# A transformer block on one core: order of the input turn, engine of the modulation, size of a product, and slots of a store

### Which function is being tuned?

```python
# x: (2, 1024, 128), float32
mod = (silu(c) @ wmod).reshape(2, 6, 1, 128)
sa, ca, ga, sb, cb, gb = (mod[:, i] for i in range(6))
ga = (2 * (ga >= 0) - 1) * maximum(abs(ga), 0.25)      # gb alike
h = layernorm(x) * (1 + ca) + sa
x = x + ga * attention(h)      # 16 query heads, 4 key heads of 64, rope, alibi, softmax over 1024 keys, @ Wo
h = layernorm(x) * (1 + cb) + sb
x = x + gb * ffn(h)

def ffn(x):                    # two layers of:
    h = shift_token(x)         # second half of the features one token later
    q, k, v = split(h @ wqkv)  # 8 heads of 64
    q, k = rotary_xpos(l2norm(q) * qs, l2norm(k) * ks)
    x = x + local_attention(q, k, v) @ wo              # windows of 64 and the window before, masked softmax
    h = layernorm(shift_token(x)) * lg + lb
    a, g = split(h @ w1 + b1)
    return x + (a * gelu(g)) @ w2 + b2
```

### What was edited?

The pair slots become three, and the loads of the first three heads' queries are issued at three different steps. The gate rows are computed ahead of the first loop over tiles. The product with the inverses is made in four parts of 256 columns, at four key tiles. The three operations of the modulation go from VectorE to GpSimd. In an attention step TensorE's turn_x moves to the end, with other waits, and ScalarE's take_oT goes ahead of take_qkT, and take_hT to the end.

```diff
@@ -175,10 +175,10 @@
         with ExitStack() as ph:
             sb = sb_in(ph)
-            NBLK, VS = (H + KV) // 2, 4
+            NBLK, VS, PS = (H + KV) // 2, 4, 3
             v_sb = sb("v_sb", [P, VS, KW])
-            tH = sb("tH", [P, 2, NBLK, 2 * P], F32R)
-            tL = sb("tL", [P, 2, NBLK, 2 * P], F32R)
+            tH = sb("tH", [P, PS, NBLK, 2 * P], F32R)
+            tL = sb("tL", [P, PS, NBLK, 2 * P], F32R)
             w_sb = sb("w_sb", [P, QW + 2 * KW])
             rope = sb("rope_sb", [P, TB, 2, HD])
             wmod_sb = sb("wmod_sb", [P, 6 * D])
@@ -229,7 +229,7 @@
             low_done = sem("low_done")
-            t_out = [[sem(f"t_out{b}{s}") for s in range(2)] for b in range(B)]
+            t_out = [[sem(f"t_out{b}{s}") for s in range(PS)] for b in range(B)]
             v_out = [[sem(f"v_out{b}{s}") for s in range(VS)] for b in range(B)]
             def need_v_sent(eng, t):
@@ -237,16 +237,20 @@
                 if t >= VS:
                     eng.wait_ge(v_out[(t - VS) // TB][t % VS], 16 * ((t - VS) % TB // VS + 1))
+            def pairs_in(b, last):
+                return len([p for p in range(b * TB // 2, last + 1) if p % PS == last % PS])
             def need_pair_sent(eng, t):
-                pair = t // 2 - 2
+                pair = t // 2 - PS
                 if pair >= 0:
-                    eng.wait_ge(t_out[pair // (TB // 2)][pair % 2], 64 * (pair % (TB // 2) // 2 + 1))
+                    eng.wait_ge(t_out[pair // (TB // 2)][pair % PS], 64 * pairs_in(pair // (TB // 2), pair))
             def need_landed(eng, b):
-                for s in range(2):
-                    eng.wait_ge(t_out[b][s], 64 * (TB // 4))
+                for last in range((b + 1) * TB // 2 - PS, (b + 1) * TB // 2):
+                    eng.wait_ge(t_out[b][last % PS], 64 * pairs_in(b, last))
                 for s in range(VS):
                     eng.wait_ge(v_out[b][s], 16 * (TB // VS))
@@ -315,8 +319,8 @@
                         if t == TB + 1:
                             need_landed(sp, 0)
                             load_kv(sp, 0, 0)
-                            for i in range(3):
-                                load_qa(sp, i, i)
+                        if t in (TB + 1, TB + 3, TB + 5):
+                            load_qa(sp, (t - TB) // 2, (t - TB) // 2)
                     def store_pair(t, s):
                         if t % 2 == 0:
@@ -327,7 +331,7 @@
                             need(sp, done, NPT * (t + 1))
                             for d, blocks in ((qa_d, slice(0, H // 2)), (k_d, slice(H // 2, NBLK))):
                                 sp.dma_start(d[b, :, n, :, tiles, :].rearrange("j p t c -> p j (t c)"),
-                                             tensor[:, pair % 2, blocks, :].bitcast(F32)).then_inc(t_out[b][pair % 2], 16)
+                                             tensor[:, pair % PS, blocks, :].bitcast(F32)).then_inc(t_out[b][pair % PS], 16)
                     over_tiles([(first_heads, 3), (store_pair, 3), (store_v, 2)])
@@ -394,7 +398,7 @@
                             need_pair_sent(act, t)
                         for n in range(NPT):
                             need(act, tr_done, NPT * t + n + 1)
-                            act.activation(part(tH, t // 2 % 2, n, t), turned_part(n), ACT.Copy,
+                            act.activation(part(tH, t // 2 % PS, n, t), turned_part(n), ACT.Copy,
                                            scale=HD ** -0.5 if n < NPT - 1 else 1.0).then_inc(high_done, 1)
                     over_tiles([(modulate, 1), (ln_apply, 0), (take_v, 2), (high_parts, 3)])
@@ -418,7 +422,7 @@
                     dve.tensor_copy(cols[:, :, 0], mod_ps[:, 0, :]).then_inc(mod_step, 1)
                     dve.tensor_scalar(cols[:, :, 1], mod_ps[:, 1, :], 1.0, None, ALU.add).then_inc(mod_step, 1)
-                    def make_rows(b, s):
+                    def make_rows(b):
                         dve.wait_ge(mod_mm, 2 + b)
                         ps = banks(4 + b).rearrange("p (m d) -> p m d", d=D)
@@ -435,10 +439,6 @@
                         dve.tensor_copy(rows[:, b, 1, :], ps[:, 1, :]).then_inc(mod_step, 1)
                         dve.tensor_scalar(rows[:, b, 2, :], ps[:, 2, :], 1.0, None, ALU.add).then_inc(mod_step, 1)
-                    def first_rows(t, s):
-                        if t < B:
-                            make_rows(t, s)
                     def ln_stats(t):
                         s = t % 2
                         dve.bn_stats(bn[:, s, :], X[:, t, :]).then_inc(ln_step, 1)
@@ -476,19 +476,21 @@
                             need_pair_sent(dve, t)
                         for n in range(NPT):
                             need(dve, high_done, NPT * t + n + 1)
-                            dve.scalar_tensor_tensor(part(tL, t // 2 % 2, n, t), turned_part(n),
+                            dve.scalar_tensor_tensor(part(tL, t // 2 % PS, n, t), turned_part(n),
                                                      HD ** -0.5 if n < NPT - 1 else 1.0,
-                                                     part(tH, t // 2 % 2, n, t).bitcast(F32), ALU.mult, ALU.subtract)\
+                                                     part(tH, t // 2 % PS, n, t).bitcast(F32), ALU.mult, ALU.subtract)\
                                 .then_inc(low_done, 1)
                     dve.wait_ge(ld_x[0], 16)
                     for t in range(2):
                         ln_stats(t)
                     ln_shift(0)
+                    make_rows(0)
                     for t in range(2, TB):
                         ln_stats(t)
+                    make_rows(1)
                     ln_shift(1)
-                    over_tiles([(products, 2), (first_rows, 2), (low_parts, 3), (stats_ahead, 1)])
+                    over_tiles([(products, 2), (low_parts, 3), (stats_ahead, 1)])
                 @block.tensor
                 def _(pe):
@@ -498,14 +500,12 @@
                         last = pe.matmul(banks(7)[:, B * m:B * m + B], wmod_sb[:, m * D:(m + 1) * D],
                                          silu[:, :], start=True, stop=True)
                     last.then_inc(mod_mm, 1)
+                    pe.wait_ge(wide_done, B)
+                    for b in range(B):
+                        pe.matmul(banks(4 + b), silu_wide[:, b, :], wmod_sb[:, 2 * D:6 * D], start=True, stop=True)\
+                            .then_inc(mod_mm, 1)
                     pe.wait_ge(ld_ident, 16)
                     pe.wait_ge(mod_step, 2)
-                    def gate_rows(t, s):
-                        if t < B:
-                            pe.wait_ge(wide_done, B)
-                            pe.matmul(banks(4 + t), silu_wide[:, t, :], wmod_sb[:, 2 * D:6 * D], start=True, stop=True)\
-                                .then_inc(mod_mm, 1)
                     def x_transposed(t, s):
                         need(pe, xn_done, t + 1)
@@ -538,7 +538,7 @@
                                 last = pe.transpose(turned_part(n)[:, j, :], src, ident[:, :])
                             last.then_inc(tr_done, 1)
-                    over_tiles([(x_transposed, 1), (project, 2), (gate_rows, 2), (transposed, 3)])
+                    over_tiles([(x_transposed, 1), (project, 2), (transposed, 3)])
         fsb = sb_in(whole)
@@ -606,18 +606,18 @@
             need(pool, rstd_done, t)
             pool.tensor_tensor(rstd[:, t, :], var_eps[:, t, :], minus_half[:, 0:1], ALU.pow).then_inc(rstd_done, 1)
-        def modulate_out(dve, t):
+        def modulate_out(pool, t):
             s = t % 2
-            need(dve, rstd_done, t + 1)
-            need(dve, xf_done, t - 1)
-            dve.tensor_scalar(xn[:, s, :], X[:, t, :], mv[:, t, 0:1], rstd[:, t, :], ALU.subtract, ALU.mult)\
+            need(pool, rstd_done, t + 1)
+            need(pool, xf_done, t - 1)
+            pool.tensor_scalar(xn[:, s, :], X[:, t, :], mv[:, t, 0:1], rstd[:, t, :], ALU.subtract, ALU.mult)\
                 .then_inc(mod_step, 1)
-            dve.wait_ge(mod_step, 2 * t + 1)
-            dve.tensor_tensor(xn[:, s, :], xn[:, s, :], rows[:, t // TB, cbr, :], ALU.mult).then_inc(mod_step, 1)
-        def shifted_out(dve, t):
-            need(dve, mod_step, 2 * t + 2)
-            dve.tensor_tensor(XF[:, t, :], xn[:, t % 2, :], rows[:, t // TB, sbr, :], ALU.add).then_inc(xf_done, 1)
+            pool.wait_ge(mod_step, 2 * t + 1)
+            pool.tensor_tensor(xn[:, s, :], xn[:, s, :], rows[:, t // TB, cbr, :], ALU.mult).then_inc(mod_step, 1)
+        def shifted_out(pool, t):
+            need(pool, mod_step, 2 * t + 2)
+            pool.tensor_tensor(XF[:, t, :], xn[:, t % 2, :], rows[:, t // TB, sbr, :], ALU.add).then_inc(xf_done, 1)
         DQ = N // 4
         with ExitStack() as ph:
@@ -659,6 +659,7 @@
             inv_done = sem("inv_done")
             o_done = sem("o_done")
             NP, ND = len(POOL_SUMS), len(DVE_SUMS) - 1
+            QUARTERS = 4
             def scores(s):
@@ -694,7 +695,7 @@
```

(36 more changed lines are left out.)

### Where does the old version spend its time?

How to read it: one execution, slowest core, us unless ns; L and a number is a source line. 1 busy time by engine, 2 the same in 40 slices (tenths; PEclk the granted TensorE clock), 3 DMA queues, 4 the chain that set the end, 5 groups by cost and what they waited for, 6 DMA issues and landing times. The chain is left out here.

```text
span 1216.2 us, 23070 instructions
## 1 busy us (share of the span) xinstructions
PE 1091.9 (90%) x8352; PEld 666.1 (55%) x8352; DVE 902.6 (74%) x1584; ACT 638.2 (52%) x1000; POOL 685.9 (56%) x478
## 2 busy tenths in 40 slices
PE   5873799999999999999999999578899898999988
PEld 3552354554455545454544547446566795666678
DVE  6984776777777777777677744699998589888767
ACT  2442265656656665556565652145555555555554
POOL 3662156666667566665666665475555337555516
PEclk9996699999999999999999999789999999999999
DMA  8799412514325143152421100201111100111111
GB/s 245 252 246 341 103 39 59 113 37 100 72 49 114 38 107 71 41 114 50 101 71 36 45 19 26 72 18 29 31 24 37 25 2 18 30 30 31 31 26 34
DMA packets 83455, 89.02 MB, mean 73 GB/s; under 512 B 32740, under 2 KB 66064, under 8 KB 83344
## 3 DMA queue, kind: packets, MB, share of 16 engines
q1 hardware_dynamic: 83344, 87.55, 28.5%
HBM read 53.57 MB, written 24.25 MB: 64 GB/s over the span
## 5 line engine op out<-in xcount | busy, mean ns | idle before, releaser
L823 DVE CUSTOM_DVE_ANT_0 junk<-psum,alibi 128x1024 bf16<-128x1024 f32 x256 | 312.9, 1222 | 165.6 <-PE psum L888 158.3
L795 ACT ACTIVATE E<-psum,keybias_sb 128x1024 f32<-128x1024 f32 x256 | 274.8, 1112 | 190.2 <-PE psum L912 176.9
L732 POOL TENSOR_TENSOR xpos_sb<-xpos_sb,E 128x1024 f32<-128x1024 f32 x96 | 231.1, 2408 | 138.7 <-ACT E L795 134.3
L924 PE MATMUL psum<-E,V 128*64 128x512 f32 x1024 | 247.9, 605 | 0.0
L888 PE MATMUL psum<-KH,QH 64*128 64x512 f32 x512 | 121.2, 469 | 25.2 <-DVE M L823 20.0
L924 PEld LDWEIGHTS psum<-E,V 128*64 128x64 f32 x1024 | 62.1, 136 | 117.7 <-issue 111.7
L888 PEld LDWEIGHTS psum<-KH,QH 64*128 64x128 f32 x512 | 49.7, 190 | 119.2 <-DVE M L823 104.5
L736 POOL TENSOR_TENSOR xpos_sb<-xpos_sb 128x1024 f32<-128x1024 f32 x32 | 76.0, 2375 | 69.0 <-DVE xpos_sb L833 69.0
L912 PE MATMUL psum<-QH,KH 64*128 64x512 f32 x512 | 102.4, 396 | 0.7 <-DVE M L823 0.7
L912 PE MATMUL psum<-QL,KH 64*128 64x512 f32 x512 | 101.6, 392 | 0.0
L912 PE MATMUL psum<-QH,KL 64*128 64x512 f32 x512 | 101.5, 392 | 0.0
(11 more groups left out here) (145 smaller groups left out, 2143.8 us busy)
## 6 DMA issues: line engine op xcount, KB each, us to landing
QH<-qa_scratch SPq DMA_DIRECT2D x64, 256.0 KB, 4.7
qa_scratch<-tH SPq DMA_DIRECT2D x8, 1024.0 KB, 5.1
qa_scratch<-tL SPq DMA_DIRECT2D x8, 1024.0 KB, 7.4
QL<-qa_scratch SPq DMA_DIRECT2D x64, 128.0 KB, 4.8
XF<-inverse_scratch SPq DMA_DIRECT2D x32, 256.0 KB, 3.5
vp_att<-v_att SPq DMA_DIRECT2D x64, 128.0 KB, 2.3
KH<-k_scratch SPq DMA_DIRECT2D x16, 256.0 KB, 3.9
KL<-k_scratch SPq DMA_DIRECT2D x16, 256.0 KB, 5.1
```

Source lines behind the costliest of these rows:

```text
L732: pool.tensor_tensor(sum_p[:, s, :], first, E[:, k % 4, :], ALU.add)\
L795: act.activation(E[:, k % 4, :], scores(k % 2), ACT.Exp, bias=kb).then_inc(exp_done, 1)
L823: dve.tensor_tensor_reduce(junk[:, :], banks(max_bank(i, k), 2), alibi[:, s, :], -1.0, BIG, ALU.add, ALU.min, M[:, s, k:k + 1]).then_inc(m ...
L924: last = pe.matmul(banks(6 + i % 2)[HD * ch:HD * ch + HD, :], V[:, g, k, :], E[:, k % 4, ch * 512:(ch + 1) * 512], start=(k == 0), stop=(k ...
```

### How long did it take before?

| | |
|---|---|
| time, median of 3 runs | 1219.91 us |
| profiled execution | 1218.02 us, span 1216.2 us, granted clock 0.966 |
| busy: TensorE, VectorE, ScalarE, GpSimd | 1091.9, 902.6, 638.2, 685.9 us |
| first stage, 60 to 130 us | TensorE 40.47, VectorE 46.13, DMA share 0.90, 274 GB/s |
| loop over heads, 400 to 730 us | TensorE 323.30, VectorE 232.37, ScalarE 198.13, GpSimd 211.37 |
| local attention and MLP, 830 to 1000 us | TensorE 154.65, VectorE 142.74, ScalarE 92.69, GpSimd 81.22 |
| one attention step in the chain of waits | layer 0: 10.68 us (867.00 to 877.68); layer 1: 10.09 us (1047.16 to 1057.25) |

### What was expected?

Three stages bounded differently: ScalarE's wait for a stored pair slot, TensorE behind VectorE's maxima, and TensorE waiting for the weighted output. Terms 12 + 9 + 21 = 42 us, 1220 - 42 = 1178 us, range 1163 to 1194.

### What happened to the run time?

The edit saved 4.0% of the run time.

The changed kernel took 1169.16 us (median of 4 runs, 1168.54 to 1173.57), against 1219.97 us for the kernel before beside it: a ratio of 0.9599, 95% interval 0.9577 to 0.9621, or 51 us less. The forecast was 1178. The execution that was profiled, 1173.57 us with a span of 1171.8 us and a granted clock of 0.965, is the slowest of the four; the others had 0.971 to 0.974.

| moment, us | before | after | difference |
|---|---|---|---|
| head block starts (first alibi row on ScalarE) | 120.57 | 115.64 | -4.9 |
| output projection starts (first matmul) | 739.8 | 724.0 | -15.8 |
| first modulation | 778.3 | 761.6 | -16.7 |
| end of the span | 1216.2 | 1171.8 | -44.4 |

The account below looks back on a forecast made before the run.

Parts of the forecast that it names:

- Local attention, 21 us forecast: Local attention: TensorE's wait for the weighted output goes, VectorE drops modulation; steps of 9.6 us in both layers, about 21 us gained.
- 13 steps a layer: Local attention: the gain was counted as 13 x 1.1 plus 13 x 0.5, about 21 us.
- VectorE's relief: Local attention: VectorE drops modulation, whose first operation alone means 1.3 us; layer 0 steps counted at 13 x 1.1 us.
- The feared collision: Local attention: modulation on GpSimd collides with VectorE's normalise and delays the inverse norms, part of the slower case.
- way to the other side: Slower case, chance 0.03: collision and oT first add 1 us in 26 steps, stage one's stores move their wait; about 1225 us.
- Loop over heads, 9 us forecast: Loop over heads: quarter products fit VectorE's spare time; sixteen products cost TensorE about 1 us each at most; 9 us gained.
- the size of a quarter: Loop over heads: a quarter of the 3.36 us product, about 0.84 us, fits VectorE's spare 0.6 to 1.0 us per key tile.
- First stage, 12 us forecast: First stage: ScalarE's 15.59 us stand eased by third slot and moved loads, 11 us gained, plus 1 us from gate rows.
- part of the stall: First stage: DMA engines stay busy, so part of ScalarE's stall returns as a wait for the last stores; 11 us still gained.
- The gate rows, for which 1 us was counted: First stage: gate rows now delay the first products but no longer hold the first turns; 1 us gained.

### Why the forecast held, and where its steps were off

The forecast of 42 us less (1178 us, between 1163 and 1194) met 51 us less (1169.16 us). **The main cause is the local attention, where TensorE no longer waits in the middle of a step and VectorE no longer carries the modulation:** a step fell from 10.68 us (layer 0) and 10.09 us (layer 1) to 9.09, and the last block (local attention and MLP) from 437.9 to 410.2 us, 27.7 of the 44.4 us between the two traces. With the order of the step (TensorE's turn of the input and the order of ScalarE's copies) alone put back the kernel took 1193.41 us (ratio 0.9808 to the kernel before, where the changed one has 0.9599), 25.6 us more, and TensorE waited again for the weighted attention output ahead of the turn of the input, 15.1 us over 22 tiles. With the modulation alone put back on VectorE it took 1179.92 us, 12.1 more.

- **Local attention, 21 us forecast.** Mechanism right, size too small. The forecast put the new step at 9.6 us, with TensorE's own work near 9.2 and ScalarE's copy of the turned attention output, now ahead of q and k, making these 0.5 us later. That delay costs nothing: the mask products start 0.09 us after k is copied, and TensorE fills the time with the output projection and the turn of the input. TensorE's own work is the whole step: it is busy 9.09 us of 9.09. The forecast's 13 steps a layer would have been 34 us by the measured differences (1.59 and 1.00 us), against 27.7 to 30.6 in the traces, so its count of steps was somewhat high.
- **How the two parts combine.** The forecast counted VectorE's relief as 1.1 us a step in layer 0 and the order as 0.5 in layer 1. With one part put back, the longer of two loops rules. With the new order and the modulation on VectorE, VectorE runs without a gap and the step of layer 0 is 10.28 us; with the modulation on GpSimd and the old order it is 10.08; only both give 9.09. The step before, 10.68, was longer than either: TensorE was busy 9.56 us and VectorE 9.99 of it, so that neither was the whole bound. In layer 1, which has no modulation, the order alone gives the whole 1.0 us. So the two parts are not worth the same: the last block took 437.9 us before, 432.7 with the modulation moved alone, 418.1 with the new order alone, and 407.2 to 410.2 with both.
- **The feared collision.** The forecast's way to the other side was that modulation on GpSimd would delay VectorE's normalise. A normalise does stretch in places (mean 1431 ns in the last block, where 1216 is the median), but VectorE has the time to spare, busy 7.97 us of a 9.09 us step. What the forecast had too small is the load on GpSimd, which was to have over 4 us a step to spare: in a step of layer 0 it was busy 5.72 us of 10.69 and is now busy 8.75 of 9.09.
- **Loop over heads, 9 us forecast.** The trace gave 10.9, and with the product whole again the kernel took 1179.01 us, 11.2 more, while TensorE's waits for the maxima returned (11.8 us, 14 times). The step that was wrong is the size of a quarter: 3.36 us was divided by four to 0.84, as if the product worked all that time. It mostly waited for GpSimd, as told below; a quarter takes 0.41 to 2.63 us, 1.28 in the mean. That the quarters fit all the same is, as far as the timeline shows, due to the maxima between them: behind two long quarters two maxima start with no idle time before them, and ahead of the third VectorE stands again, for 0.26 us.
- **First stage, 12 us forecast, 11 from the slots and loads and 1 from the gate rows.** This step failed in size and in its split. The stage gave 4.9 us between the two traces, and up to 7.2 by three more traces with the same first stage. ScalarE's stand of 15.59 us for a pair slot went, but the DMA engines are occupied through it (share 1.04 to 1.09, up to 385 GB/s), and the stage ends with the last store's issue, so 12.69 us of standing came back at the end. The forecast said that part of the stall would return as a wait for the last stores, and put far too little on it. (It also put 17 MB on the DMA engines between 60 and 130 us; 274 GB/s over 70 us are 19.2.) With two slots instead of three the kernel took 1167.69 us, the same, with 13.0 us of waits for slots; with two slots and all loads at one step 1171.79, some 3 us more, which the interval does not tell from zero. The gate rows, for which 1 us was counted, gave about 4: with them put back into the first loop, the loads of the heads start at 75.05 us instead of 70.70 and the kernel took 1172.95 us. Computed ahead, they let the first tile be turned sooner (its high part is copied at 24.81 us, before the change at 27.79, and with the gate rows put back at 29.13), so stores begin sooner. That the last store then comes sooner because the queue has less left to move when it fills fits these times, and no run tests it by itself.

The errors of the forecast partly cancel, which is luck: 7 us too many in the first stage, 2 and 7 too few in the other two. The remaining 6 us between the two traces' 44.4 and the medians' 50.8 come from the executions that were profiled: the changed kernel's is 4.4 us above its median, at a lower granted clock (0.965 where the others have 0.971 to 0.974), and that of the kernel before is 2.0 below. The trace of the kernel with two slots, whose time is that of the changed one, lies 50.7 us below the trace before: 6.7 in the first stage, 11.4 in the loop, 2.0 in the output projection and 30.6 in the last block. By it the forecast was 5 us too high in the first stage, 2 too low in the loop and 10 too low in the last block, and it counted nothing for the output projection.

### What carries over to other kernels?

When an engine stands and waits for a buffer to be stored, look at the DMA share in that stretch before counting the stand as gain: here the DMA engines were occupied throughout, a third buffer moved the idle time to the end of the stage, and an earlier first store shortened it. Moving fewer bytes would be the other way to try; no run tested it. In a pipelined step, work out the loop of each engine with each part of the change alone and with both: in layer 0 the order alone took 0.40 us off a step and the modulation's move alone 0.60, and both took 1.59. So a part is priced in the state that the other part leaves, and not by its own busy time. A long operation on an engine that feeds the bound can be cut into pieces that lie between the waits: here that gave 11 us, although the pieces kept VectorE busy 81.5 us in sum instead of 50.9.

### What did the hardware show?

**VectorE's operations with two SBUF inputs end only after GpSimd's running one.** The timeline of the kernel before has the two engines 0.1 us apart:

```profile
355.50 2.37 POOL L732 TENSOR_TENSOR xpos_sb<-xpos_sb,E 128x1024 f32<-128x1024 f32 x1
355.60 3.36 DVE L846 TENSOR_TENSOR OT<-OT,XF 128x1024 f32<-128x1024 f32 x1
```

GpSimd's sum ends at 355.50 + 2.37 = 357.87 us and the product at 355.60 + 3.36 = 358.96, 1.09 us later; the shortest product of the kernel takes 1226 ns in all. The quarters of the changed kernel show it piece by piece; GpSimd first, then VectorE:

```profile
345.23 2.39 POOL L733 TENSOR_TENSOR xpos_sb<-E 128x1024 f32<-128x1024 f32 x1 [0.17 <-POOL xpos_sb L737]
347.76 2.38 POOL L733 TENSOR_TENSOR xpos_sb<-xpos_sb,E 128x1024 f32<-128x1024 f32 x1
351.90 2.37 POOL L733 TENSOR_TENSOR xpos_sb<-xpos_sb,E 128x1024 f32<-128x1024 f32 x1 [1.76 <-ACT E L796]
```

```profile
345.78 2.13 DVE L848 TENSOR_TENSOR OT<-OT,XF 128x256 f32<-128x256 f32 x1
...
348.97 1.45 DVE L848 TENSOR_TENSOR OT<-OT,XF 128x256 f32<-128x256 f32 x1
...
351.48 0.42 DVE L848 TENSOR_TENSOR OT<-OT,XF 128x256 f32<-128x256 f32 x1
```

The first two end at 347.91 and 350.42, each 0.28 to 0.29 us after the sum that was running (347.62 and 350.14); the third finds GpSimd idle and takes 0.42. The maxima beside them, which read PSUM and SBUF, stay at 1.21 to 1.23 us. The Trainium skill (SBUF — State Buffer, section "SBUF: two separate sides") says that a VectorE operation in a two-port mode, or with two SBUF inputs while GpSimd reads SBUF, and a GpSimd operation hold one port pair by turns, as "an exclusive lock, not a bandwidth split". These rows agree. The first modulation operation, which has one SBUF tensor of 128x128 as its input, behaves alike: on VectorE it took 0.21 us at the least and 1.29 in the median, and at 875.01 us of the kernel before it ended 0.09 us after the GpSimd operation that was running (876.31 and 876.22). No run shows in which mode it ran.

**The rate of the DMA engines.** Windows of 5 us in the first stage, with stores of q and k to DRAM on their way, moved 377 to 385 GB/s at a share of 1.08 to 1.09. Another window, with a share of 1.13, moved 216 GB/s, so the share tells that the engines are occupied and not how much they move. The Trainium skill (DMA: Bandwidth & Descriptors, section "Where 436 GB/s comes from") says that the side of the DRAM (HBM), at about 358 GB/s, binds such transfers, a figure that it works out as a rate shared by two cores. This kernel runs on one core, and the measured rate is above that figure; the measurement decides.
